# An LSTM layer with residual: h in fp32 kept in the output buffer, and the residual added there for two steps at once

## The edit

The tile `hT` is gone. h in fp32 is written to the place in `y` that its step's output will have (`h_of(t)`), and the first step's h is loaded there too. The output is then made in place, h times its unscale plus x. It is made for the two steps of a pair by one instruction, which stands behind h of the even step that follows the pair; before, each step's stood behind its own h. The first three pairs and the pair at step 22 keep two instructions, which also stand behind the following even step; step 126 has one of its own. The wait for the store of a slot moves from the output to h in fp32.

```diff
+        def h_of(t):
+            return y[:, t % YS, :]
...
-                    mm = product_kc(t, hT, w32[1], 0, kc)
+                    mm = product_kc(t, h_of(t - 1), w32[1], 0, kc)
...
             def h_and_rest(t):
-                nc.vector.tensor_tensor(hT[:, :], tanhcT[:, :], oT[:, :], ALU.mult).then_inc(hT_ready, 1)
+                if t % C == 0 and t >= YS:
+                    dve.wait_ge(stored[t % YS // C], 16 * (t // YS))
+                nc.vector.tensor_tensor(h_of(t), tanhcT[:, :], oT[:, :], ALU.mult).then_inc(hT_ready, 1)
                 dve.wait_ge(hi_ready, 2 * (t - N32 + 2))
                 dve.wait_ge(hT_ready, t + 1)
-                nc.vector.tensor_tensor(hT_lo[:, :], hT[:, :], hT_hi[:, :], ALU.subtract).then_inc(lo_ready, 1)
+                nc.vector.tensor_tensor(hT_lo[:, :], h_of(t), hT_hi[:, :], ALU.subtract).then_inc(lo_ready, 1)
...
-            def output(t, unscale):
-                u = t % YS
-                if u % C == 0 and t >= YS:
-                    dve.wait_ge(stored[u // C], 16 * (t // YS))
+            def h_unscale_of(t):
+                return h_unscale[0 if t + 1 < NA else 1] if t + 1 >= N32 else 1.0
+
+            def output(t):
                 dve.wait_ge(hT_ready, t + 1)
...
-                    nc.vector.scalar_tensor_tensor(out=y[:, u, :], in0=hT[:, :], scalar=unscale,
+                    nc.vector.scalar_tensor_tensor(out=h_of(t), in0=h_of(t), scalar=h_unscale_of(t),
                                                    in1=x_all[:, t * XC:(t + 1) * XC], op0=ALU.mult,
                                                    op1=ALU.add).then_inc(y_ready, 1)
+
+            def pair_output(t):
+                if t < NF or t + 1 < NA <= t + 2:
+                    output(t)
+                    output(t + 1)
+                else:
+                    dve.wait_ge(hT_ready, t + 2)
+                    both = y[:, t % YS:t % YS + C, :].rearrange("p t c -> p (t c)")
+                    nc.vector.scalar_tensor_tensor(out=both, in0=both, scalar=h_unscale_of(t),
+                                                   in1=x_all[:, t * XC:(t + C) * XC], op0=ALU.mult,
+                                                   op1=ALU.add).then_inc(y_ready, C)
...
-                if t + 1 < T:
-                    output(t, h_unscale[r] if scaled else 1.0)
+                if t > 0 and t % C == 0:
+                    pair_output(t - C)
+                if t == T - C:
+                    output(t)
                 (after_even if t % C == 0 else after_odd)(t // C)
```

More of the change, by code:

```diff
@@ L107, in lstm_residual_kernel @@
         tanhcT = sb("tanhcT", [P, KC * B])
-        hT = sb("hT", [P, KC * B])
         hT_hi = sb("hT_hi", [P, KC * B], fp16)
@@ L271, in _ @@
                 if n == 0:
-                    sp.dma_start(hT[:, :], h0T).then_inc(h0_loaded, 16)
+                    sp.dma_start(h_of(-1), h0T).then_inc(h0_loaded, 16)
             for n in range(NX):
@@ L824, in h_by_halves @@
                     turn(t, 1)
-                    times_o(t, 0, hT, hT_half)
+                    times_o(t, 0, h_of(t), hT_half)
                     turn_o(1)
                     last_output(0)
-                    times_o(t, 1, hT, hT_ready)
+                    times_o(t, 1, h_of(t), hT_ready)
                     last_output(1)
@@ L845, in h_and_rest @@
             def h_and_rest(t):
-                nc.vector.tensor_tensor(hT[:, :], tanhcT[:, :], oT[:, :], ALU.mult).then_inc(hT_ready, 1)
+                if t % C == 0 and t >= YS:
+                    dve.wait_ge(stored[t % YS // C], 16 * (t // YS))
+                nc.vector.tensor_tensor(h_of(t), tanhcT[:, :], oT[:, :], ALU.mult).then_inc(hT_ready, 1)
                 dve.wait_ge(hi_ready, 2 * (t - N32 + 2))
                 dve.wait_ge(hT_ready, t + 1)
-                nc.vector.tensor_tensor(hT_lo[:, :], hT[:, :], hT_hi[:, :], ALU.subtract).then_inc(lo_ready, 1)
+                nc.vector.tensor_tensor(hT_lo[:, :], h_of(t), hT_hi[:, :], ALU.subtract).then_inc(lo_ready, 1)
             def turn_o(k):
                 nc.vector.transpose(oT[:, halves[k]], ifo[:, k, 2 * HH:3 * HH]).then_inc(oT_ready, 1)
-            def output(t, unscale):
-                u = t % YS
-                if u % C == 0 and t >= YS:
-                    dve.wait_ge(stored[u // C], 16 * (t // YS))
+            def h_unscale_of(t):
+                return h_unscale[0 if t + 1 < NA else 1] if t + 1 >= N32 else 1.0
+            def output(t):
                 dve.wait_ge(hT_ready, t + 1)
                 if t < NF:
-                    nc.vector.scalar_tensor_tensor(out=y[:, u, :].rearrange("p (k b) -> p k b", k=KC),
-                                                   in0=hT[:, :].rearrange("p (k b) -> p k b", k=KC), scalar=unscale,
+                    h_by_kc = h_of(t).rearrange("p (k b) -> p k b", k=KC)
+                    nc.vector.scalar_tensor_tensor(out=h_by_kc, in0=h_by_kc, scalar=h_unscale_of(t),
                                                    in1=x_by_kc[:, :, t, :], op0=ALU.mult,
@@ L876, in last_output @@
                 first = (T - 1) * XC
-                nc.vector.tensor_tensor(y[:, (T - 1) % YS, s], hT[:, s], x_all[:, first + s.start:first + s.stop],
+                last_h = h_of(T - 1)[:, s]
+                nc.vector.tensor_tensor(last_h, last_h, x_all[:, first + s.start:first + s.stop],
                                         ALU.add).then_inc(y_ready, 1)
@@ L993, in _ @@
             for t in range(T):
-                r = 0 if t + 1 < NA else 1
                 scaled = N32 <= t + 1 < T
```

## The program it belongs to

```python
xz = jnp.einsum('ntd,dk->ntk', x, Wx) + b
c0 = jnp.zeros_like(h0)

def step(carry, xz_t):
    prev_h, prev_c = carry
    z = xz_t + prev_h @ Wh
    ai, af, ao, ag = jnp.split(z, 4, axis=1)
    i, f, o, g = sigmoid(ai), sigmoid(af), sigmoid(ao), jnp.tanh(ag)
    next_c = f * prev_c + i * g
    next_h = o * jnp.tanh(next_c)
    return ((next_h, next_c), next_h)

_, hs = jax.lax.scan(step, (h0, c0), jnp.swapaxes(xz, 0, 1))
return x + jnp.swapaxes(hs, 0, 1)
```

## The kernel as it stood

| | |
|---|---|
| time, median of 3 runs | 660.8 us (660.29 to 660.89) |
| the profiled execution: time / span | 660.32 us / 658.5 us |
| TensorE (PE) busy | 651.9 us (99%) |
| VectorE (DVE) busy | 535.1 us (81%), 2444 instructions |
| ScalarE (ACT) busy | 421.2 us (64%) |
| chain that ended last | PE 96%, DVE 2%, ACT 1%, DMA 1% |
| y, steps 6 to 126 (L865) | 121 instructions of 0.346 us |

### Its profile

One profiled execution on the slowest core, in us unless ns is written; L12 is line 12 of the kernel. 1 busy time (PEld: TensorE's weight loads), 2 busy tenths in 40 slices (PEclk: granted clock), 3 DMA queues, 4 the chain that ended last, 5 costly groups with the idle time before them and its releaser, 6 DMA issues.

```text
span 658.5 us, 37241 instructions
## 1 busy us (share of the span) xinstructions
PE 651.9 (99%) x16124; PEld 430.1 (65%) x16124; DVE 535.1 (81%) x2444; ACT 421.2 (64%) x1469; POOL 4.5 (1%) x8
## 2 busy tenths in 40 slices
PE   8999999999999999999999999999999999999997
PEld 3334444447767777677677676776776767767786
DVE  4988888898888878878878888888888887887765
ACT  3777887756656656656566566666665665666653
POOL 0010000000000000000000000000000000000000
PEclk9999999999999999999999999999999999999999
DMA  9970000000000000000000000000000000000000
GB/s 347 410 295 18 10 18 19 10 18 20 12 20 20 12 19 21 11 20 20 18 13 21 19 12 20 20 11 21 19 12 19 21 11 20 20 13 19 21 19 20
DMA packets 14612, 27.88 MB, mean 42 GB/s; under 512 B 1776, under 2 KB 11376, under 8 KB 13552
## 3 DMA queue, kind: packets, MB, share of 16 engines
q1 hardware_dynamic: 13392, 24.45, 10.0%
q10 hardware_dynamic: 1056, 1.05, 0.5%
HBM read 17.10 MB, written 8.39 MB: 39 GB/s over the span
## 4 chain that ended last, share of the span: by engine, by line
PE 96%; DVE 2%; ACT 1%; DMA 1%; issue 0%; SPq 0%; DVEq 0%; ACTq 0%
PE z L291 55%; PE z L372 34%; PE z L307 4%; PE z L299 3%; PE z L453 1%; DMA x_all<-in_x 1%; DVE c L783 0%; ACT x_abs L629 0%; DVE c L774 0%; DVE ig L778 0%; DVE cT L787 0%; DVE oT L852 0%; DVE hT_hi L843 0%; ACT ifo L514 0%; ACT ifo L535 0%
## 5 line engine op out<-in xcount | busy, mean ns | idle before, releaser
L514 ACT ACTIVATE ifo<-z 128x128 f32<-128x128 f32 x244 | 68.7, 282 | 171.6 <-PE z L291 171.4
L372 PE MATMUL z<-wh,wx 128*32 128x256 f16 x4800 | 148.3, 273 | 0.0
L291 PE MATMUL z<-wh_hi,hT_hi 128*32 128x512 f16 x1856 | 140.5, 379 | 0.4 <-DVE hT_hi L843 0.3
L291 PE MATMUL z<-wh_lo,hT_hi 128*32 128x512 f16 x1856 | 140.3, 379 | 0.0
L372 PEld LDWEIGHTS z<-wh,wx 128*32 128x32 f16 x4800 | 128.4, 97 | 13.3
L291 PE MATMUL z<-wh_hi,hT_lo 128*32 128x512 f16 x1856 | 120.2, 379 | 0.0
L774 DVE TENSOR_TENSOR c<-ifo,c 128x64 f32<-128x64 f32 x256 | 57.5, 225 | 76.9 <-ACT ifo L514 72.1
L372 PE MATMUL z<-wx_hi,wx 128*32 128x256 f16 x2400 | 111.3, 273 | 0.0
L528 ACT ACTIVATE tanhcT<-cT 128x64 f32<-128x64 f32 x256 | 65.7, 257 | 36.1 <-DVE cT L787 31.2
L291 PEld LDWEIGHTS z<-wh_lo,hT_hi 128*32 128x32 f16 x1856 | 49.7, 97 | 50.5
L291 PEld LDWEIGHTS z<-wh_hi,hT_lo 128*32 128x32 f16 x1856 | 49.7, 97 | 50.5
(11 more groups left out here) (99 smaller groups left out, 823.8 us busy)
## 6 DMA issues: line engine op xcount, KB each, us to landing
out_y<-y SPq DMA_DIRECT2D x63, 128.0 KB, 1.9
x_all<-in_xT SPq DMA_DIRECT2D x15, 512.0 KB, 16.1
wh<-in_wh SPq DMA_DIRECT2D x4, 1024.0 KB, 16.3
wx<-in_wx SPq DMA_DIRECT2D x3, 1024.0 KB, 9.5
wx<-in_wx ACTq DMA_DIRECT2D x2, 512.0 KB, 5.2
x_all<-in_x SPq DMA_DIRECT2D x1, 288.0 KB, 4.0
bias_raw<-in_bias SPq DMA_DIRECT2D x1, 256.0 KB, 3.1
x_all<-in_xT SPq DMA_DIRECT2D x1, 128.0 KB, 19.2
```

Source lines behind the costliest of these rows:

```text
L291: mm = pe.matmul(z_row(t, j), stationary[:, cols + kc * B:cols + (kc + 1) * B], moving[:, kc * W + j * G:kc * W + (j + 1) * G], start=Fals ...
L372: mm = pe.matmul(z_quarter(t, part, j), a[:, first + i * B:first + (i + 1) * B], b(i, j), start=False, stop=True, skip_group_check=True)
L514: nc.scalar.activation(ifo[:, k, 0:2 * HH], zk[:, 0:2 * HH], ACT.Sigmoid, scale=unscale).then_inc(if_ready, 1)
```

## A guess before measuring

The prediction took TensorE to set the pace, with VectorE's saving of about 12 us off the path and the longer even step absorbed by idle time; the sum of 0 ± 0.5 us gave 660.7 us, range 659.9 to 661.5.

## Timing with the edit

New time over old: 1.0016, so close to no change.

| | before | after |
|---|---|---|
| time, median of 19 runs each | 660.31 us (660.10 to 660.89) | 661.47 us (660.97 to 662.58) |
| ratio | | 1.0016, 95% interval 1.0009 to 1.0022 |
| span of the profiled execution | 658.5 us | 659.3 us |
| DVE busy | 535.1 us, 2444 instructions | 530.8 us, 2385 instructions |
| y, steps 6 to 126 | 121 of 0.346 us | 59 pairs of 0.48 us and 3 singles |

The account below looks back on a forecast made before the run.

Parts of the forecast that it names:

- TensorE sets the pace, and VectorE's saved work is off the path: Between 180 and 620 us: TensorE busy 439.91 of 440.00 us, VectorE 360.49 us; removing half the y instructions gains no time.
- forecast saving of 12 us: VectorE's y instructions: 0.21 us saved per two steps, about 12 us over 59 pairs, all off the path.
- The longer even step fits into the idle time: Even steps on VectorE: 0.14 us longer, absorbed by 0.77 us of idle time before the following step's cell.
- The start gains and loses a few tenths: Early steps, where VectorE has little idle time: gains and losses together at most a few tenths of a us.
- The sum: 0 ± 0.5 us: Whole kernel: all gains and losses together change the time by 0 ± 0.5 us; chance of same 0.91.
- The strongest way to the slower side: 61 even steps: moved wait and longer step delay h's low half some 0.04 us each, giving 663.2 us; slower chance 0.05.

## Afterwards

### Why the prediction was wrong

The forecast was no change, 660.7 us; measured were 661.47 us against 660.31 us (+0.16%, interval 0.09% to 0.22%).

**The cause.** In VectorE's program there is a place every 128 instructions at which an instruction can start late, by 0.18 to 0.35 us against the same instruction in other steps, with nothing to wait for that the profile shows. The kernel before runs 51 VectorE instructions per pair of steps, and from step 23 to step 118 every such place fell behind the first half of h, which TensorE waits for, and cost nothing. With 50 per pair they fall elsewhere: three late instructions stand between the gates and the high half of h (0.21, 0.21 and 0.20 us lost) and one is the very last y (0.15 us, and the span ended 0.47 us later against it). With one instruction put back into each odd step, and all else of the change kept, the kernel took 660.04 us against 660.61 us of before (ratio 0.9994, interval 0.9985 to 1.0003). With one instruction taken out of the kernel before and nothing else changed, it took 662.54 us against 660.61 us (1.0028, interval 1.0018 to 1.0039). With only the late instruction at the end moved off the last y, by 19 waits in steps 123 and 125, the changed kernel took 660.99 us against 660.61 us (1.0008, interval 0.9999 to 1.0017).

**TensorE sets the pace, and VectorE's saved work is off the path: right.** VectorE had 4.3 us less to do and nothing came of it; every undisturbed step takes 4.88 us in both kernels. The forecast saving of 12 us is what the lengths of VectorE's instructions lost (680.7 to 668.1 us added up); they overlap, so its busy time fell by less.

**The longer even step fits into the idle time: right.** The idle time ahead of the cell fell from 0.77 to 0.64 us, the forecast 0.14 us. The wait for the store ahead of h cost nothing that can be measured: it is also in the kernel with one instruction put back into each odd step, which was no slower than before.

**The start gains and loses a few tenths: right in size, not in reason.** VectorE's changed order in the first 24 steps moved no gates; the jumps there (-0.19 us at step 8, +0.10 us at step 14) are late instructions at other places.

**"The sum: 0 ± 0.5 us": the step that failed.** It added up durations and idle times as if an engine's instructions cost the same wherever they stand in the program. The term that it put at nothing is the count of instructions: one less per pair shifts each 128th place, +0.62 us in three steps and +0.62 us at the end, less 0.55 us that the kernel before lost at two such places (ahead of the gates of steps 8 and 125) and the changed kernel did not. The strongest way to the slower side, a low half of h that comes 0.04 us too late in each even step, did not happen.

The late places go with the loading of the program. The profile's page counts 38 packets of queue 14, kind instruction (39 after), 0.31 MB, 8 KB each; in the DMA records such a packet starts about 0.67 us behind most late instructions. The Trainium skill, "Runtime: NRT & Kernel Launch", section "Instruction fetch mechanics", has blocks of 256 instructions, whose crossing is "mostly hidden". The traces fit this on TensorE, as far as 126 packets of 16 KB for its 32,379 records tell, and differ on VectorE: there the places are 128 apart, and on the path a late one mostly costs 0.2 to 0.36 us. That the engine waits for its block is inferred from these numbers; no run took the loading away.

**What stays open.** In the profiled execution the loss is 0.8 us, in the medians 1.16 us, and the times of the changed kernel are spread wider. TensorE's late start of 0.16 us ahead of step 126's gates has no releaser in the trace, and no run isolates it. It looks like the same thing on TensorE: it is number 31,937 of TensorE's 32,379 records (from 0, weight loads counted), and a 16 KB instruction packet starts 1.15 us behind it. The kernel before with one wait less per pair has TensorE's late starts at the same number and 256 further, again 1.15 and 1.20 us ahead of such packets. Why TensorE is on time there in the other three kernels, and why less than half of VectorE's places are late, is not shown.

### What to carry to other kernels

In an unrolled loop with tight chains, count the instructions of an engine's program, semaphore waits included: here a change of one VectorE instruction per turn moved the places at which it can start late, and that was worth -0.06% to +0.28% with the work as good as unchanged. For differences of some tenths of a percent, lay the two traces beside each other step by step: here the jumps in single steps were such places, where a cost of the new order would have been a drift in every step. Add or remove a wait that is already met, and see whether the difference stays, before it is put down to the change.

### What the runs showed of the hardware that was not expected

- VectorE's late instructions stand at numbers 63 + 128 k, counted from 0, in the traces of all five kernels (before, changed, and three variants). A place cost nothing where VectorE would have waited anyway or worked ahead of need, 0.2 us between the gates and h, and up to 0.36 us where a semaphore instruction stands ahead.
- A late instruction near the end cost twice. In the two kernels that have one at the last y (the changed one, and the one before with one wait less), the last two stores land 1.9 us behind their issue, in the other three 1.5 us, and the span ends 2.6 us behind the start of the last y instead of 2.1 us. In these two an 8 KB instruction packet runs meanwhile (657.41 to 657.84 us in the changed kernel), in the others none. That it holds up the landing is inferred: the packets of the last store themselves start 0.83 us behind its issue in the changed kernel as in the kernel before. The stores of before, then of after, from 655.6 us on (KB each, us to landing):

```profile
out_y<-y SPq DMA_DIRECT2D x2, 32.0 KB, 1.5
```

```profile
out_y<-y SPq DMA_DIRECT2D x2, 32.0 KB, 1.9
```

- One wait less per pair of steps on an engine that is not the bottleneck, and nothing else, made the kernel before slower by 1.9 us. Its profiled execution, with a span 2.8 us longer, has 1.8 us of that from VectorE's late places, 0.7 us from TensorE's late starts near the end, and 0.3 us from a later start of the first gates.
